# Row-maxima matmuls over 126 rows and score matmuls over 128 rows of the array, instead of 48 and 50

## The edit

Both operands are now filled over all 128 partitions at the start, `q_op` with 0 and `k_op` with -1; the operands' DMAs overwrite rows 0 to 47. The maxima go to rows 126 and 127 of `q_op`. The A matmuls contract over rows 0 to 125, the S matmuls over all 128. The counts of the memset semaphore move by one. Nothing else changes: the number of matmuls, their columns and the order of the steps are the same.

```diff
-ROWS_A = 48
-ROWS_B = 50
+ROWS_A = 126
+ROWS_B = 128
@@ SyncE, operands of a stage
-                        sp.wait_ge(s_rows, 1)
+                        sp.wait_ge(s_rows, 2)
@@ SyncE, maxima
-                        sp.dma_start(q_op[48 + half:49 + half, g * GCOLS:(g + 1) * GCOLS], mrow[32 * half:32 * half + 8, g % NG, :])\
+                        sp.dma_start(q_op[ROWS_A + half:ROWS_A + half + 1, g * GCOLS:(g + 1) * GCOLS], mrow[32 * half:32 * half + 8, g % NG, :])\
@@ TensorE, first A step
-                        pe.wait_ge(s_rows, 1 + NB)
+                        pe.wait_ge(s_rows, 2 + NB)
@@ GpSimd, at the start
-            for n, (rows, value) in enumerate([(k_op[32:50, :], -1.0)]
+            for n, (rows, value) in enumerate([(q_op, 0.0), (k_op, -1.0)]
                                               + [(v[:, :, 64:65], 1.0) for v in v1]
                                               + [(neg_half, -0.5), (round_col[:, :], -ROUND)]):
                 pool.wait_ge(*((s_rows, n) if n else (s_pool, 2)))
                 pool.memset(rows, value).then_inc(s_rows, 1)
-            pool.wait_ge(s_rows, 3 + NB)
+            pool.wait_ge(s_rows, 4 + NB)
```

## The computation

```python
# x: (16, 256, 512) f32; per sublayer: x = layernorm(x + f(x))
p1 = softmax(einsum('bthd,bshd->bhts', q1, k1) * scaling)   # head dim 16
p2 = softmax(einsum('bthd,bshd->bhts', q2, k2) * scaling)
attn = p1 @ v - lambda_full * (p2 @ v)                      # rms norm, Wo
...
q = Wq @ x + bq; k = Wk @ c + bk; v = Wv @ c + bv           # (b, 256, 512), 16 heads of 16 channels
out = Wo @ (softmax(q.T k * SCALE) v) + bo
...
out = (silu(x @ wu.T) * (x @ wg.T)) @ wd.T                  # ternary weights
```

## Where the time went without the edit

| | |
|---|---|
| time, median of 3 runs | 485.15 us (476.58 to 499.32) |
| profiled execution, its own time | 478.24 us |
| its span on the slowest core | 476.2 us (cores: 471.3 to 476.2) |
| mean granted TensorE clock, 8 cores | 0.782 to 0.787 |
| PE busy | 397.5 us (83%) x3226 |
| DVE busy | 308.1 us (65%) |
| ACT busy | 250.1 us (53%) |
| POOL busy | 214.3 us (45%) |
| chain that ended last | PE 54%, DVE 20%, issue 8%, DMA 7%, ACT 5% |

### Profiler output for the unedited kernel

One profiled execution on the slowest core, in us unless ns is written; L12 is line 12 of the kernel. 1 busy time (PEld: TensorE's weight loads), 2 busy tenths in 40 slices (PEclk: granted clock), 3 DMA queues, 4 the chain that ended last, 5 costly groups with the idle time before them and its releaser, 6 DMA issues.

```text
span 476.2 us, 8364 instructions; the slowest of 8 cores (471.3 to 476.2 us)
## 1 busy us (share of the span) xinstructions
PE 397.5 (83%) x3226; PEld 213.1 (45%) x3226; DVE 308.1 (65%) x570; ACT 250.1 (53%) x437; POOL 214.3 (45%) x131
## 2 busy tenths in 40 slices
PE   0965399788978669697699889988999989989995
PEld 0731157444454332242235333333566665548852
DVE  1539657478477979776776766577568854365642
ACT  3424059567373572283367688874686465314410
POOL 7000335754562664247246666872645558500000
PEclk9995579789579675555967855557699999999999
DMA  8786346745724250631113462371100000000001
GB/s 214 209 201 140 89 178 179 204 169 79 257 77 149 38 119 22 95 90 46 39 46 90 57 189 90 77 167 46 45 2 2 2 2 1 2 22 24 1 1 44
DMA packets 18567, 41.74 MB, mean 88 GB/s; under 512 B 3424, under 2 KB 9696, under 8 KB 18144
## 3 DMA queue, kind: packets, MB, share of 16 engines
q1 hardware_dynamic: 18528, 41.20, 33.4%
HBM read 33.72 MB, written 1.05 MB: 73 GB/s over the span
## 4 chain that ended last, share of the span: by engine, by line
PE 54%; DVE 20%; issue 8%; DMA 7%; ACT 5%; POOL 3%; SPq 3%; POOLq 0%; DVEq 0%; ACTq 0%
PE ps_f L619 10%; PE ps_f L792 7%; PE ps_a L697 7%; PE ps_v L750 6%; PE ps_s L719 6%; DVE mcol L1156 3%; PE ps_a L808 3%; PE ps_s L792 3%; PE ps_a L792 3%; DVE mcol L1159 3%; DMA area_ops<-qk_h 2%; PE ps_s L619 2%; SPq L587 2%; PE ps_a L692 2%; DMA area_ops<-mrow 2%
## 5 line engine op out<-in xcount | busy, mean ns | idle before, releaser
L981 POOL TENSOR_TENSOR area_prob<-area_prob 128x1024 f16<-128x1024 f32 x96 | 184.8, 1935 | 107.8 <-ACT area_prob L917 106.6
L917 ACT ACTIVATE area_prob<-ps_s 128x512 f32<-128x512 f32 x192 | 108.1, 601 | 34.6 <-PE ps_s L719 18.8
L1159 DVE TENSOR_REDUCE mcol<-ps_a 128x1 f32<-128x512 f32 x128 | 84.5, 685 | 25.1 <-PE ps_a L697 24.3
L697 PE MATMUL ps_a<-area_ops 48*128 48x512 f16 x128 | 65.8, 535 | 8.8 <-DVE mcol L1159 5.9
L750 PEld LDWEIGHTS ps_v<-values,area_prob 128*128 128x128 bf16 (+1 forms) x1536 | 54.5, 104 | 41.4 <-issue 22.6
L750 PE MATMUL ps_v<-values,area_prob 128*128 128x33 f16 (+1 forms) x1536 | 63.5, 193 | 6.1 <-ACT sums L926 5.9
L719 PE MATMUL ps_s<-area_ops 50*128 50x512 f16 x128 | 59.3, 492 | 4.6 <-ACT area_prob L917 2.6
L1156 DVE TENSOR_REDUCE mcol<-ps_a 128x2 f32<-128x512 f32 x64 | 42.6, 686 | 20.6 <-PE ps_a L692 20.2
L692 PE MATMUL ps_a<-area_ops 48*128 48x256 f16 x128 | 29.9, 334 | 15.5 <-DVE mcol L1156 8.9
L990 POOL TENSOR_TENSOR rrms<-msq,small 128x8 f32<-128x8 f32 x8 | 13.5, 1692 | 50.3 <-DVE msq L1199 46.2
L792 PE MATMUL ps_f<-fx_l,w 128*128 128x256 f16 x144 | 33.9, 281 | 0.0
(11 more groups left out here) (197 smaller groups left out, 694.4 us busy)
## 6 DMA issues: line engine op xcount, KB each, us to landing
area_act<-in_w_ffn SPq DMA_DIRECT2D x48, 512.0 KB, 4.6
area_ops<-qk_h SPq DMA_DIRECT2D x32, 128.0 KB, 4.6
area_prob<-in_wa SPq DMA_DIRECT2D x4, 512.0 KB, 9.5
area_ops<-qk_l SPq DMA_DIRECT2D x16, 128.0 KB, 5.0
hid<-in_xT SPq DMA_DIRECT2D x2, 512.0 KB, 5.4
area_prob<-in_wa SPq DMA_DIRECT2D x1, 1024.0 KB, 13.4
area_act<-in_wx SPq DMA_DIRECT2D x1, 1024.0 KB, 14.4
hid<-in_ctx_in SPq DMA_DIRECT2D x2, 512.0 KB, 5.2
```

The costliest lines, as they stand in the source:

```text
L697: last = pe.matmul(bank_a(s), q_op[0:ROWS_A, i * P:(i + 1) * P], k_op[0:ROWS_A, h * D:(h + 1) * D], start=True, stop=True)
L917: act.activation(prob32[t % N32][:, half * BANK:(half + 1) * BANK], bank(s), ACT.Exp, scale=SCALE)\
L981: pool.tensor_tensor(prob_lo[t % NPL], prob32[t % N32], prob_hi[t % N32], ALU.subtract)\
L1159: dve.tensor_reduce(mcol[:, g % NG, n:n + 1], bank_a(s), AX.X, ALU.max).then_inc(a_free.sem, 1)
```

## Measured

New time over old: 0.9365, so faster.

The kernel became faster: 447.29 us against 481.27 us, medians of 4 runs each. The ratio is 0.9365 with a 95% interval of 0.9329 to 0.9401, and of some 477 us that is 30 us. (Both medians contain executions in which the cores of one die or both ran slower; the ratio and the 477 us don't.) The profiled execution has a span of 444.1 us against 476.2.

What follows compares the result with a forecast made beforehand. TensorE, largely at the lower clock from 48 to 360 us, was taken as the busiest engine in most stretches. Half of a 68 us ceiling, 34 us, off the profiled 478 us gives 444 us, range 426 to 468.

Steps and rivals of the forecast that it cites:

- Full rows, even rows of zeros, raise the clock.: TensorE, 48 to 360 us: main theory that the clock goes by how much of the array works; 0.50 becomes full clock.
- Nothing gets longer on TensorE.: Matmuls on TensorE: instruction count and columns stay, so the added rows lengthen nothing there.
- The added memset costs nothing.: Start of the kernel: a memset of about 6.92 us runs on an idle GpSimd before the first operands are ready.
- At most 68 us by the other engines' busy time, half of it 34 us.: Thirteen stretches, 48 to 360 us: ceiling 68 us from 5.3 each, halved for stretches already at 0.8 and imperfect overlap.
- 168 to 192 us gives at most 2.5 us, as VectorE is nearly full there.: Stretch 168 to 192 us: the busiest other engine bounds the gain at 2.5 us.
- The A matmuls get nearer to half of 568 ns.: A matmuls on TensorE, 568 ns each before the change, should get nearer to half of that.
- GpSimd becomes a limit.: Chunks of the kernel: GpSimd's 1930 ns per chunk becomes a limit once the A matmuls shorten.
- Or zero rows don't count, or short waits for VectorE set the clock, and the time stays.: Strongest rival: matmuls keep their length, time stays at 478 to 485 us; chance given for within 2%: 0.13.

## Afterwards

### Why the prediction was right, and where steps of it missed

The main cause: with 126 and 128 rows instead of 48 and 50, TensorE is granted the higher clock, 2.4 GHz, for much more of the attention stages, where it ran largely at 1.2 GHz and was often the engine that held the others. Over the cross attention, from the first to the last 512-column maxima matmul, the mean granted clock went from 0.68 to 0.87. The stage in which TensorE had been busy for 24 us without a gap at 0.50 now has 1.00. Its busy time falls from 397.5 to 335.2 us and the time by 6.35%, 30 us.

- **"Full rows, even rows of zeros, raise the clock."** Right. Filling the unused rows without running over them took the same time as before (ratio 1.0004, 0.9959 to 1.0050); with the score matmuls over 128 rows alone the kernel took 468.8 us, with the maxima matmuls over 126 alone (and the subtraction of the maxima left out) 470.1, with both 447.3; and with zeros in both operands in 48 of the added rows 447.7. It was read from two stretches of the trace: one that was fully busy and slow, and one that was less busy and fast. The Trainium skill, "TensorE: Matmul & The Clock Gate", Part 1, says that an activity monitor sets the clock by how busy TensorE has been. The trace agrees only in part: in this kernel 24 us with TensorE busy all the time stood at 0.50, and the stage went to 1.00 when nothing but rows, and the values that fill them, was added.
- **"Nothing gets longer on TensorE."** Right within 3 ns: the 512-column maxima matmul's shortest and longest durations are 374 and 631 ns over 48 rows, 376 and 634 over 126. The Trainium skill, "TensorE: Matmul & The Clock Gate", "Why this matters for your kernels", says that a single matmul with 32 rows takes as long as one with 128. The trace agrees at either clock, for 48 rows against 126.
- **"The added memset costs nothing."** Right. The two memsets take 13.91 us where one took 6.92, on an idle GpSimd, and end at 15.6 us; the kernel with these alone was not slower (ratio 1.0004).
- **"At most 68 us by the other engines' busy time, half of it 34 us."** The sum came out close, 30 us by the ratio and 32.1 in the profiled span. The closeness is in part luck. The ceiling (in each stretch, the time less that of the busiest other engine) was scaled up from four stretches of 24 us; over all thirteen of them the same bound is 79.8 us, and half of that would have been 40. The halving itself was a guess that fitted. TensorE's busy time fell by 62.3 us, and 30.2 us of that came back as idle time (476.2 - 397.5 = 78.7 us before, 444.1 - 335.2 = 108.9 after).
- **"168 to 192 us gives at most 2.5 us, as VectorE is nearly full there."** Right. The same work now lies some 10 us earlier: from the first 512-column maxima matmul to the first 512-column score matmul it was 23.4 us (from 174.9) and is 21.9 us (from 165.1), so 1.5 us are won, and the clock went from 0.50 to 0.66. VectorE is the busiest engine in both, 21.69 and 20.68 us. Full rows alone don't hold the clock up here: in 164 to 172 us of the new kernel it is 0.50, with TensorE busy 5.76 of the 8 us.
- **"The A matmuls get nearer to half of 568 ns."** Missed in size: in 96 to 288 us their mean is 450 ns. The recorded duration at the higher clock is 376 ns, not 284, since it includes more than the distance to the next matmul, which did halve from 0.42 to 0.21 us.
- **"GpSimd becomes a limit."** Missed: ScalarE did. In the stage that TensorE had filled, ScalarE is now busy 24.00 of 24 us and GpSimd 22.12, and the chain that ended last is by over 80% ScalarE's steps and has none of GpSimd's. What the 512-column score matmuls wait for is ScalarE: idle time of 10.5 us before them grew to 30.8. ScalarE has the weight quantisation besides the exponentials in the same stage, and the two together set what a faster TensorE is worth there.
- **"Or zero rows don't count, or short waits for VectorE set the clock, and the time stays."** This was the way to the other side, and it didn't come. With zeros in both operands in 48 of the added rows the time was 447.7 us; and the low clock of the stage that was full had no waits in it.

### What to carry to other kernels

Read the granted clock beside the busy time: where TensorE is busy all the time at 0.50, the stage may shrink, and if its matmuls contract over few rows, padding them with zero rows is worth a try: here it cost 2 to 3 ns a matmul. Pad all the kinds of short matmuls in a stage, as one kind alone brought 1.6 or 1.8% here and both 6.35%; 94 and 96 rows already brought 5.75%, 62 and 64 only 0.6%. The gain ends at the next busiest engine of each stretch, so add up the others' busy times stage by stage before counting on the halved matmuls.

### What the runs showed of the hardware

- Zeros in both operands in 48 of the added rows hold the clock as well as -1 against zeros: 447.7 and 447.3 us, with clocks of 0.89 to 0.91 and of 0.89 to 0.90.
- The effect isn't proportional to the rows: 14 more rows than before brought 0.6%, 46 more 5.75%, 78 more 6.35%. How much of the last flattening is the clock (0.86, then 0.89) and how much the other engines, the runs don't separate. Nor do they tell whether single rows count or blocks of them: 48, 50, 62 and 64 rows all lie in two blocks of 32, 94 and 96 in three, 126 and 128 in four, and no count just past 64 was tried.
- A GpSimd memset takes 6.9 us for 8192 f16 elements per partition, over 18 partitions as over 128 (6.92 us for one, 13.91 for two).
- In the profiled execution of the new kernel all eight cores have a granted clock of 1.00 from 312 to 420 us, with TensorE busy 100.0 to 100.2 of the 108 us on each. The Trainium skill, "TensorE: Matmul & The Clock Gate", Part 1, gives 13/16 once three cores of a die run dense matmuls. This execution doesn't show it, and for this kernel the measurement decides; many of these matmuls have ternary weights. The 0.79 of 192 to 216 us on the slowest core is a mix of the two levels (1.00 in 192 to 200, 0.50 in 204 to 208).
